# A four-stage decoder kernel: the second attention reads its first batch's turned context, and opens with rows, keys and queries ahead of the last down products

**Profile.** One profiled execution on the slowest core, in us unless ns is written; L12 is line 12 of the kernel. 1 busy time (PEld: TensorE's weight loads), 2 busy tenths in 40 slices (PEclk: granted clock), 3 DMA queues, 4 the chain that ended last, 5 costly groups with the idle time before them and its releaser, 6 DMA issues.

```text
span 1975.9 us, 43601 instructions
## 1 busy us (share of the span) xinstructions
PE 1918.8 (97%) x13828; PEld 1464.4 (74%) x13860; DVE 1300.2 (66%) x4035; ACT 1030.9 (52%) x2687; POOL 781.6 (40%) x1439
## 2 busy tenths in 40 slices
PE   6999999999999799999999999999999989999998
PEld 5888888888888544444447888888888867787875
DVE  5777777677776677688875565655556566544475
ACT  5777677776777644544444444444444443222252
POOL 2555445554546745455542122221222222222263
PEclk9999999999999999999999999999999999999999
DMA  6332233223325468665542222122121226322131
GB/s 221 122 124 84 83 122 126 83 83 103 145 80 203 147 142 190 165 148 139 138 114 103 77 68 95 54 86 76 66 95 54 86 101 219 100 84 72 64 129 43
DMA packets 197371, 219.01 MB, mean 111 GB/s; under 512 B 105440, under 2 KB 115680, under 8 KB 197232
## 3 DMA queue, kind: packets, MB, share of 16 engines
q1 hardware_dynamic: 197232, 217.41, 35.3%
HBM read 143.95 MB, written 50.35 MB: 98 GB/s over the span
## 4 chain that ended last, share of the span: by engine, by line
PE 90%; DVE 3%; issue 2%; POOL 1%; DMA 1%; ACT 1%; SPq 0%; DVEq 0%; POOLq 0%; ACTq 0%
PE bank L1093 19%; PE bank L1079 18%; PE bank L2581 13%; PE bank L1783 10%; PE bank L1149 8%; PE bank L1162 6%; PE bank L1798 5%; PE bank L1132 5%; PE bank L1069 2%; DMA b_hqT<-b_hq 1%; PE bank L2487 1%; PE bank L2620 1%; POOL b_raw L1480 0%; DVE m_hrow L2418 0%; POOL a_probs L527 0%
## 5 line engine op out<-in xcount | busy, mean ns | idle before, releaser
L527 POOL TENSOR_SCALAR a_probs<-a_probs,a_rinv 128x256 f32<-128x256 f32 x512 | 237.4, 482 | 302.1 <-DVE a_rinv L862 302.1
L652 ACT ACTIVATE a_probs<-a_probs,a_negm 128x256 f32<-128x256 f32 x512 | 254.6, 502 | 113.3 <-DVE a_negm L846 112.6
L527 POOL TENSOR_SCALAR c_probs<-c_probs,c_rinv 128x256 f32<-128x256 f32 x128 | 67.1, 534 | 375.0 <-DVE c_rinv L862 375.0
L846 DVE CUSTOM_DVE_ANT_0 a_probs<-bank,a_mbias 128x256 f32<-128x256 f32 x512 | 191.7, 417 | 5.6 <-PE bank L1132 3.7
L2581 PE MATMUL bank<-m_xnT,m_s 128*128 128x512 f32 x768 | 187.2, 395 | 2.8 <-DVE m_hid L2322 2.8
L855 DVE COPY a_pT<-bank 128x512 f32<-128x512 f32 x128 | 88.2, 689 | 137.5 <-PE bank L1149 137.3
L652 ACT ACTIVATE c_probs<-c_probs,c_negm 128x256 f32<-128x256 f32 x256 | 127.1, 500 | 89.2 <-DVE c_negm L846 89.2
L2581 PEld LDWEIGHTS bank<-m_xnT,m_s 128*128 128x128 f32 x768 | 144.5, 191 | 34.3 <-DVE m_hid L2322 3.3
L1149 PE MATMUL bank<-a_ident,a_probs 128*128 128x128 f32 x1024 | 155.4, 275 | 8.3 <-ACT a_pT L660 4.6
L1149 PEld LDWEIGHTS bank<-a_ident,a_probs 128*128 128x128 f32 x1024 | 122.1, 141 | 26.0 <-issue 8.6
L1783 PE MATMUL bank<-b_wg,b_xqT 128*128 128x512 bf16 x500 | 130.7, 381 | 5.2 <-ACT b_gate L1590 3.6
(11 more groups left out here) (285 smaller groups left out, 4405.9 us busy)
## 6 DMA issues: line engine op xcount, KB each, us to landing
kept<-a_cT SPq DMA_DIRECT2D x32, 512.0 KB, 5.6
m_ew<-in_L_ffn_w_dram SPq DMA_DIRECT2D x24, 512.0 KB, 7.9
a_cbuf<-in_ctx_dram SPq DMA_DIRECT2D x16, 512.0 KB, 6.5
a_xbuf<-in_x_dram SPq DMA_DIRECT2D x16, 512.0 KB, 5.8
a_resb<-in_x_dram SPq DMA_DIRECT2D x16, 512.0 KB, 4.3
x<-a_resb SPq DMA_DIRECT2D x16, 512.0 KB, 2.8
b_xbuf<-x SPq DMA_DIRECT2D x32, 256.0 KB, 2.9
b_resb<-x SPq DMA_DIRECT2D x32, 256.0 KB, 3.3
```

The costliest lines, as they stand in the source:

```text
L527: last = nc.gpsimd.tensor_scalar(pr, pr, rinv[:, s, r:r + 1], 0.0, ALU.mult, ALU.add)
L652: nc.scalar.activation(pr, pr, ACT.Exp, bias=negm[:, s, h % 2, t:t + 1], scale=-1.0, accum_out=ssum[:, s, QT * (h % 2) + t:QT * (h % 2) + ...
L846: nc.vector.tensor_tensor_reduce(out=probs[:, s, h % 2, t], in0=s_bank[h][:, t * SEQ:(t + 1) * SEQ], in1=mbias[:, el.par], scale=-sm_scale ...
```

**Timings so far.**

| what | value |
|---|---|
| median of 3 runs (lowest to highest) | 1976.47 us (1975.31 to 1977.74) |
| the profiled execution's own time | 1977.67 us |
| its span in the profile | 1975.9 us |
| TensorE busy (PE) | 1918.8 us, 97% |
| VectorE, ScalarE, GpSimd busy | 1300.2, 1030.9, 781.6 us |
| chain that ended last: PE, DVE, issue, POOL, DMA | 90%, 3%, 2%, 1%, 1% |
| turned context loaded by stage c, issue to landing | 3.2 to 4.3 us, median 3.7 |
| first turned-context load in stage c issued | 1042.50 us |
| 24 products of 256 columns (keys of batch 1, on the chain) | 3.07 us |
| the first weights of stage m: issued; first read | 1545.2 us; 1585.3 us |

**Reference program.**

```python
x = x + L0_xattn(ctx, ctx, layernorm(x), mask_all_ones, Wv, bv, Wk, bk, Wq, bq, Wo, bo)   # 16 heads
x = x + L0_ffn(layernorm(x), w_gate, w_up, w_down)       # int8 rows, ternary weights, inner 2048
x = x + L1_xattn(layernorm(x), ctx, mask, ln_g, ln_b, Wq, Wkv, Wo)                        # 8 heads
x = x + L1_ffn(layernorm(x), w_gate, w1, w2, w3, sw1, sw2, sw3, expert_bias)              # top 2 of 8, plus shared
# x and ctx: (16, 256, 512) float32
# attention: q = xn @ Wq; k = ctx @ Wk; v = ctx @ Wv; softmax(q k^T * scale, masked) @ v @ Wo
```

**Change tried.** Stage c no longer loads, turns and splits the context of its first batch: it loads the two kept parts, issued at tile 30 of stage b's 32, and for that the buffer `cT` moves to a place that stage b's hidden rows leave free at that point; `xbuf1` moves to where `cT` was. The units of the first batch were `tc0 tc1 tx0 tx1 k0` | last down products | `q0 v0` scores `v1 k1 q1`, and are now `tx0 tx1 k0 q0` | last down products | `v0` scores `k1 q1 v1`. VectorE makes the mask bias at tile 28 in place of 30. Stage m's first weights go where `cT` now is, so their load waits for the last use of an even batch's context.

```diff
--- before.py
+++ after.py
@@ -176,7 +176,7 @@
 
     wv, wk, wq, wo = [placed(w, [P, 2, KC, DIM], F32R) for w in ("wv", "wk", "wq", "wo")]
     xbuf = [placed(f"xbuf{i}", [P, QT, DIM]) for i in range(2)]
-    cbuf = [placed(f"cbuf{i}", [P, QT, DIM]) for i in range(1 if prior else 2)]
+    cbuf = None if prior else [placed(f"cbuf{i}", [P, QT, DIM]) for i in range(2)]
     qT = [placed(f"qT{i}", [P, 2, KC, SEQ], F32R) for i in range(2)]
     kT = [placed(f"kT{i}", [P, 2, KC, SEQ], F32R) for i in range(2)]
     xnT = placed("xnT", [P, 2, KC, SEQ], F32R)
@@ -256,7 +256,7 @@
 
     PROLOGUE = ["tc0", "tc1", "tx0", "tx1", "k0", "k1", "q0", "v0", "v1", "q1"]
     if prior:
-        PROLOGUE = ["tc0", "tc1", "tx0", "tx1", "k0", "q0", "v0", "v1", "k1", "q1"]
+        PROLOGUE = ["tx0", "tx1", "k0", "q0", "v0", "k1", "q1", "v1"]
     units = UnitOrder(PROLOGUE, UNITS, BEHIND, batches)
     NCOLS = sum(b is not None for b in (q_bias, k_bias, v_bias, ln_gain, ln_bias, out_bias))
 
@@ -318,7 +318,9 @@
 
     last = Element(0, batches - 1, batches)
     context_from = "v1" if prior else "tc1"
+    but_one = Element(0, batches - 2, batches)
     gone = {"x": (xn_ready, batches * QT), "context": (x_done, units.count(ALL, context_from, last)),
+            "even context": (x_done, units.count(ALL, context_from, but_one)),
             "xn": (x_done, units.count(ALL, "tx1", last)), "wv": (x_done, units.count(ALL, "v1", last)),
             "wk": (x_done, units.count(ALL, "k1", last)), "wq": (x_done, units.count(ALL, "q1", last)),
             "even q, k": (s_done, (batches - 1) * QUADS * S_SETS), "odd q, k": (s_done, batches * QUADS * S_SETS),
@@ -356,6 +358,14 @@
         for par in range(2):
             sp.dma_start(mraw[:, par], mask_in[par:par + 1, :].broadcast_to([P, SEQ])).then_inc(m_loaded[par], 16)
 
+    def load_kept(sp, el):
+
+        if not isinstance(el.n, int) or el.n > 1:
+            wait_apart(sp, x_done, units.count(ALL, "v1", el.plus(-2)))
+        for part in (HI, LO):
+            sp.dma_start(turned_context(el, part).bitcast(F32), kept[bass.ds(2 * el.n + part, 1)].rearrange("a p k n -> (a p) k n")) \
+              .then_inc(kept_loaded[el.par], 16)
+
     def sync_between(sp, tile):
 
 
@@ -364,10 +374,12 @@
         if 4 <= tile < 12:
             load_weight(sp, MADE[(tile - 4) // 2], (tile - 4) % 2)
         elif tile == 12:
-            load_first(sp, cbuf[0][:], ctx_in, 0, c_loaded)
             sp.wait_ge(*prior.made["context"])
         elif tile == 13:
             load_masks(sp)
+        elif tile == 30:
+            sp.wait_ge(*prior.gone["even hidden"])
+            load_kept(sp, Element(0, 0, batches))
 
     def sync_beside(sp, tile):
 
@@ -387,15 +399,6 @@
 
     def sync(sp, beside=None):
 
-        def load_kept(el):
-
-            last_use = "k1" if isinstance(el.n, int) and el.n == 2 else "v1"
-            if not isinstance(el.n, int) or el.n > 1:
-                wait_apart(sp, x_done, units.count(ALL, last_use, el.plus(-2)))
-            for part in (HI, LO):
-                sp.dma_start(turned_context(el, part).bitcast(F32), kept[bass.ds(2 * el.n + part, 1)].rearrange("a p k n -> (a p) k n")) \
-                  .then_inc(kept_loaded[el.par], 16)
-
         def keep(el):
             wait_apart(sp, lo_done, units.count(SPLIT, "tc1", el))
             for part in (HI, LO):
@@ -409,7 +412,7 @@
             wait_apart(sp, xn_ready, (el.n - 1) * QT)
             sp.dma_start(xbuf[el.par][:], xs).then_inc(x_loaded[el.par], 16)
             if prior:
-                load_kept(el)
+                load_kept(sp, el)
             else:
                 wait_apart(sp, x_done, units.count(ALL, "tc1", el.plus(-2)))
                 sp.dma_start(cbuf[el.par][:], cs).then_inc(c_loaded[el.par], 16)
@@ -437,7 +440,7 @@
         else:
             for par in range(2):
                 sp.wait_ge(*prior.made["all rows"][par])
-            load_kept(Element(0, 1, batches))
+            load_kept(sp, Element(0, 1, batches))
 
         def iteration(el):
             if el.has(2):
@@ -631,7 +634,7 @@
 
     def scalar_units(act, part):
 
-        for u in PROLOGUE[:2] if part == 0 else PROLOGUE[2:5]:
+        for u in PROLOGUE[:2] if part == 0 else PROLOGUE[2:4]:
             hi_of(act, Element(0, 0, batches), u)
 
     def scalar(act, beside=None):
@@ -677,15 +680,14 @@
 
         start = Element(0, 0, batches)
         if prior:
-            hi_of(act, start, "q0")
             hi_of(act, start, "v0")
             exps(start, 0, 0)
             exps(start, 0, 1)
-            hi_of(act, start, "v1")
+            hi_of(act, start, "k1")
             exps(start, 0, 2)
             exps(start, 0, 3)
-            hi_of(act, start, "k1")
             hi_of(act, start, "q1")
+            hi_of(act, start, "v1")
         else:
             hi_of(act, start, "tc0")
             hi_of(act, start, "tc1")
@@ -826,14 +828,14 @@
     def vector_beside(dve, tile):
         if 12 <= tile < 28:
             lo_of_weight(dve, MADE[(tile - 12) // KC], (tile - 12) % KC)
+        elif tile == 28:
+            mask_bias(dve, Element(0, 0, batches))
         elif tile == 29:
             row_stats(dve, Element(0, 0, batches))
-        elif tile == 30:
-            mask_bias(dve, Element(0, 0, batches))
 
     def vector_units(dve):
 
-        for u in PROLOGUE[:5]:
+        for u in PROLOGUE[:4]:
             lo_of(dve, Element(0, 0, batches), u)
 
     def vector(dve, beside=None):
@@ -893,7 +895,6 @@
 
         start = Element(0, 0, batches)
         if prior:
-            lo_of(dve, start, "q0")
             row_stats(dve, Element(0, 1, batches))
             for h in range(4):
                 scores_out(start, 0, h)
@@ -1035,7 +1036,7 @@
         v, ve = units.before_in_bank(u, el)
         if v is None:
             if prior:
-                pe.wait_ge(*prior.gone["gate bank" if u == "tc0" else "up bank"])
+                pe.wait_ge(*prior.gone["gate bank" if u == "tx0" else "up bank"])
             return
         if v[0] == "v":
             pe.wait_ge(v_done, units.count("v", v, ve))
@@ -1046,10 +1047,10 @@
 
     def context_ready(pe, el, turned):
 
-        if not prior or (isinstance(el.n, int) and el.n == 0):
+        if not prior:
             pe.wait_ge(lo_done, units.count(SPLIT, turned, el))
         else:
-            pe.wait_ge(kept_loaded[el.par], (el.index + el.par) * 32)
+            pe.wait_ge(kept_loaded[el.par], el.index * 32 + 32)
 
     def use(pe, el, u):
 
@@ -1165,11 +1166,10 @@
             last.then_inc(pv_done, 1)
 
         if prior:
-            for u in PROLOGUE[5:7]:
-                use(pe, Element(0, 0, batches), u)
+            use(pe, Element(0, 0, batches), "v0")
             pe.wait_ge(*prior.gone["all"])
             scores(Element(0, 0, batches), 0)
-            for u in PROLOGUE[7:]:
+            for u in PROLOGUE[5:]:
                 use(pe, Element(0, 0, batches), u)
         else:
             pe.wait_ge(consts_ready, 2)
@@ -1402,7 +1402,8 @@
         sp.wait_ge(prior.made["rows"][1], 16)
         load_x(sp, first[2])
 
-    gone = {"x": (xn_ready, tiles), "xn": (xq_ready, tiles), "hidden": (h_round, tiles * HALVES), "gates": (h_done, tiles * NC),
+    gone = {"x": (xn_ready, tiles), "xn": (xq_ready, tiles), "hidden": (h_round, tiles * HALVES), "even hidden": (h_round, (tiles - 1) * HALVES),
+            "gates": (h_done, tiles * NC),
             "gate bank": (silu_done, tiles * NC), "up bank": (h_done, tiles * NC), "all": (out_done, tiles)}
     made = {"rows": stored, "all rows": [(s, tiles // 2 * 16) for s in stored], "context": prior.made["context"]}
 
@@ -1989,6 +1990,7 @@
 
     def sync_first(sp):
         sp.wait_ge(cleared, 1)
+        sp.wait_ge(*prior.gone["even context"])
         load_raw(sp, 0, sw1)
 
     def sync_sums(sp, el):
@@ -2719,8 +2721,8 @@
     a_places = dict(xbuf0=0, xbuf1=4, cbuf0=8, cbuf1=12, wv=16, qT0=32, kT0=40, wk=48, wq=64, xnT=80, cT=88, xn=96,
                     qT1=100, kT1=108, wo=116, probs=132, pT=148, resb=164, vb=172, oT0=180, mraw=188, mbias=190,
                     bo_row=192, smalls=194)
-    c_places = dict(cT_odd0=0, resb=4, cT_odd1=60, xbuf1=16, oT1=20, probs=28, pT=44, oT0=52, qT0=64, kT0=72, cT=80, xnT=88, xbuf0=96,
-                    wv=100, qT1=116, kT1=124, wk=132, wq=148, wo=164, vb=180, cbuf0=188, smalls=192, xn=195, mraw=203,
+    c_places = dict(cT_odd0=0, resb=4, cT=12, cT_odd1=60, xbuf1=80, oT1=20, probs=28, pT=44, oT0=52, qT0=64, kT0=72, xnT=88, xbuf0=96,
+                    wv=100, qT1=116, kT1=124, wk=132, wq=148, wo=164, vb=180, smalls=192, xn=195, mraw=203,
                     mbias=205)
     with ExitStack() as ctx:
         banks = [ctx.enter_context(nc.psum_tensor(f"bank{i}", [P, 512], F32)) for i in range(8)]
```

**Effect.** New time over old: 0.9984, so close to no change.

The kernel after takes 1974.94 us (median of 20 runs, 1970.09 to 1979.78), the kernel before 1978.37 us (20 runs, 1975.31 to 1981.04). The ratio is 0.9984, with a 95% interval of 0.9978 to 0.9990: 3.2 us faster, 2.0 to 4.4.

What follows compares the result with a forecast made beforehand. TensorE was taken to set the time, its waits being what can be won: 2.1 us at the keys, 1.55 more given half, not all passing the first scores; 1974.4 us, 2.1 under 1976.47, range 1972.0 to 1977.0.

Steps and rivals of the forecast that it cites:

- The first keys 2.1 us earlier: Opening of stage c: row turns take the context turns' place, so first keys start near 1029.1 in place of 1031.19.
- The low clock costs 1.55 us: First keys: 24 products take 4.62 us at the 1.2 GHz level, where a later group at full clock takes 3.07 us.
- A wait that is now short enough may keep the clock up, given half: First keys: if the clock stays up, another 1.55 us goes, 3.65 in all; that was given half.
- Queries ahead of the last down products only trade places with them: Opening of stage c: moving the first queries ahead of the last down products only swaps the two.
- Not all of the win passes the first scores: First scores' copy-outs stand behind statistics awaiting a load after the last store; down products end 0.6 us earlier, or 0.9 later.
- The second scores start 2.85 us earlier at the full clock, 1.35 us at the low one: Second scores: by the new order, with their 1.40 us wait gone, they start earlier by 2.85 or 1.35 us.
- Behind the second scores the shift is kept: After the second scores TensorE is full, so the shift stays; the fourth stage's later weight load has some 35 us of slack.

**Why the prediction was right, and where a step missed.**

The prediction was 1974.4 us, 2.1 less than before, in a range of 1972.0 to 1977.0, with 0.85 on a change within 0.2%. Measured: 1974.94 us, ratio 0.9984 (0.9978 to 0.9990), 3.2 us less. That the two times are 0.5 us apart is in part luck. The forecast was counted from 1976.47 us, the median of three runs, and the kernel before takes 1978.37 us over twenty; so the start was 1.9 us too low, and the win 1.1 us too small. The way of the change, and that it stays within 0.2%, don't hang on that.

The main cause of the measured outcome is the opening of the 8-head attention. Reading the first batch's turned context, in place of turning it again, takes two turns and one of two waits from TensorE's path, and the first keys start 2.07 us earlier. With only that of the change kept, and the old order of the units, the kernel took 1974.71 us, ratio to the kernel before 0.9987 (0.9977 to 0.9996), and the scores of the second group of heads (the second scores below) started 2.04 us earlier. Positions here are counted from the start of the down products of the ternary FFN's last tile but one, which the change leaves alone. With the new order alone, and the context turned as before, it took 1978.23 us, ratio 1.0002 (0.9992 to 1.0011), and they started 0.11 us later. So no win of the order by itself is shown. On top of the 2.07 us comes the clock, where it stays up: the 24 products of the first keys took 3.11 us in place of 4.62.

Point by point:

- The first keys 2.1 us earlier. Right: 2.07 us. The wait behind the turns stayed (2.12 us), since ScalarE's copies start no earlier (5.20 us in both kernels), and the kept context was there: the wait ended with VectorE's copy of the turned rows.
- The low clock costs 1.55 us. Right: with extra turns of the identity matrix in both waits of the kernel before, the keys took 3.10 us in place of 4.62, and the second scores came 1.50 us earlier, with nothing else changed.
- A wait that is now short enough may keep the clock up, given half. It was right to give it a chance, but the wait that is left isn't shorter (2.12 us, 2.07 before); what went is the second one, 0.86 us. In four profiled executions of kernels with this very opening and a wait of 2.12 to 2.13 us, the keys took 3.11 us in three and 4.31 us in one. With the old opening, waits of 2.1 and 0.9 us, they took 4.62 and 4.44 us, in both that were profiled. The Trainium skill, in "TensorE: Matmul & The Clock Gate", Part 1, says that the window in which the gate observes TensorE runs freely and isn't reset when a kernel starts. The four equal openings with unequal clocks agree with it.
- Queries ahead of the last down products only trade places with them. Right for TensorE: the new order alone left the time where it was. But it issued the store of the last tile 2.7 us later, and the copy-outs of the first scores went back with it by 2.56 us.
- Not all of the win passes the first scores, as VectorE's row statistics wait for a load behind the last store. Right in kind: TensorE was 3.56 us ahead at the first scores, the copy-outs 1.19 us. The size missed. The last down products ended 0.70 us earlier, near the 0.6 us forecast, and the copy-outs were to move by as much; but from its issue to the row statistics the load took 4.22 us in place of 4.70. In a second execution of the same kernel it took 4.90 us.
- The second scores start 2.85 us earlier at the full clock, 1.35 us at the low one. This is the step that missed: they start 3.63 us earlier in one execution and 1.35 us in the other, and the clock over the first keys was up in both. That 1.35 us is also the figure forecast for a low clock over the keys is chance. Of the 0.78 us between 3.63 and 2.85, 0.59 are the copy-outs above (1.19 in place of 0.6); where the rest comes from stays open. The step put the one place where the clock can fall at the keys. The wait ahead of the second values, which the prediction did see, is a second such place: in the first execution it was 1.14 us long and cost nothing more; in the second it was 1.82 us long, the granted clock went down to 0.50 behind it, and the second values took 4.61 us in place of 3.02.
- Behind the second scores the shift is kept. Right up to the routed FFN: its first expert products came 3.62 us earlier in the first profiled execution and 1.35 us in the second. The later load of that stage's first weights made no wait. Inside that stage the clock moves a single execution by about as much as the change: from the first to the last group of expert products it took 351.1 us in the first executions of both kernels, and 348.2 us in the second one of the kernel after. In the first two the clock fell behind waits of 2.01 and 2.8 us, in the third it stayed up behind the same waits.

The mean of those two at the second scores, 2.5 us, lies in the measured interval of 2.0 to 4.4. That is no proof of the size, for in the routed FFN two executions of the same kernel differ by 2.9 us. How often the clock falls at each of these places in the runs that weren't profiled stays open, and so does whether the change shifts that rate.

**What to carry to other kernels.**

Where a stage opens on a chain of turn, copy, turn, copy, take a link out rather than reorder it: reordering traded a 1.40 us wait for one of 1.48 us, while the link (one pair of turns and one wait) was worth 2.07 us. Before a wait is moved, ask what comes behind it, for a wait on TensorE can cost its own length and a slower stretch after it (1.5 us here), and one that hangs on a DMA varies from run to run. In a kernel whose executions differ by several microseconds, compare traces from the last event that the change leaves alone, and only as far as the next place where the clock may fall; the spans here differed by 0.2 us where 3.6 us had been won, and two executions of one program by 2.9 us in a later stage.

**What the runs showed of the hardware.**

TensorE's clock fell in some executions and not in others behind the same work and the same wait. Behind the wait of 2.12 to 2.13 us in the opening of the 8-head attention, three executions kept 2.4 GHz, and one fell to 1.2 GHz 1.4 us after the products had begun again. Behind a wait of 2.82 to 2.87 us in the routed FFN, which all eight profiled executions have, 12 products took 4.49 or 4.50 us in two of them and 3.01 to 3.04 us in six. With 14 and 5 turns of the identity in the two waits of the old opening, leaving 0.54 and 0.32 us, it didn't fall there in the one execution profiled; two executions of that opening without them both fell.

The same 512 KB load of rows took 4.22 to 5.27 us from its issue to the instruction that waited for it, in the eight profiled executions of seven kernels.
